# Moving the copy of the values from VectorE's row of maxima to a row of its own on GpSimd

## The diff under test

VectorE's copy of a quad's values into `VX`, which stood in the middle of its 66 maxima, is taken out. GpSimd makes the same eight copies, one after the other in a row at the end of its program of the attention: the first three as soon as its work before is done, each later one when the sums that last read its slot are finished. The row on GpSimd is unrolled, with constants to wait for; in VectorE's loop the address of the copy and the count that it waited for came from a register.

```diff
@@ pool @@
         nc.gpsimd.tensor_tensor(xb[:], x[:], env.half_bproj.unsqueeze(1).broadcast_to([P, NT, C]), ALU.add).then_inc(xb_ready, 1)
+        g.wait_ge(ones_ready, SLOTS)
+        g.wait_ge(proj_out, 8)
+        for q in range(NQUAD):
+            if q >= SLOTS:
+                g.wait_ge(prob_free, (q - SLOTS + 1) * STEPS + 2)
+            nc.gpsimd.tensor_copy(VX[q % SLOTS][:, :, :, 0:D], vq[:, q, :, :].rearrange("p k (h d) -> p k h d", d=D))\
+                .then_inc(v_ready, 1)
@@ dve, largest @@
             for k in ks:
-                if k == HALVES // 2:
-
-                    if used:
-                        v.wait_ge(prob_free, (q - 1) * STEPS + 2)
-                    nc.vector.tensor_scalar(VX[slot][:, :, :, 0:D],
-                                            vq[:, bass.ds(q, 1), :, :].rearrange("p o k (h d) -> p (o k) h d", d=D),
-                                            1.0, None, ALU.mult).then_inc(v_ready, 1)
                 col, half = turn_of(k)
                 v.wait_ge(score_ready, q * HALVES + k + 1)
                 nc.vector.reduce_max(mx[:, half, col:col + 1], score[k % 3], AX_X).then_inc(score_free, 1)
```

## What the kernel has to compute

```python
logits = jnp.einsum('bqhd,bkhd->bhqk', q * scale, k)     # 16 heads of size 8, 1024 tokens, batch 2

def masked_attn(tok_mask):
    key_mask = jnp.concatenate([jnp.ones((Bx, REG), bool), tok_mask], axis=1)
    l = jnp.where(key_mask[:, None, None, :], logits, -jnp.inf)
    a = jax.nn.softmax(l, axis=-1)
    return jnp.einsum('bhqk,bkhd->bqhd', a, v)
x_pos = masked_attn(pos)
x_neg = masked_attn(~pos)
reg_out = (x_pos[:, :REG] + x_neg[:, :REG]) * 0.5
tok_out = jnp.where(pos[:, :, None, None], x_pos[:, REG:], x_neg[:, REG:])
...
return out @ W_proj + b_proj
```

## Where the time went without the edit

| what | value |
|---|---|
| time, median of three runs | 2097.97 us (2094.54 to 2099.62) |
| the profiled execution: its own time, its span | 2098.79 us, 2097.1 us |
| busy TensorE, VectorE, ScalarE, GpSimd | 1785.3, 1339.2, 921.6, 402.8 us |
| chain that ended last, by engine | TensorE 44%, VectorE 29%, GpSimd 11%, issue 9%, ScalarE 3%, DMA 2% |
| chain, the line of the maxima (L546) | 19% of the span |
| first attention's loops, 98 to 350 us: busy VectorE, TensorE, ScalarE, GpSimd | 228.09, 230.24, 169.00, 0.00 of 252 us |
| second attention's loops, 780 to 1180 us: the same | 334.20, 369.36, 274.45, 0.00 of 400 us |

### Its profile

How to read it: one execution, slowest core, us unless ns; L and a number is a source line. 1 busy time by engine, 2 the same in 40 slices (tenths; PEclk the granted TensorE clock), 3 DMA queues, 4 the chain that set the end, 5 groups by cost and what they waited for, 6 DMA issues and landing times.

```text
span 2097.1 us, 34056 instructions
## 1 busy us (share of the span) xinstructions
PE 1785.3 (85%) x11839; PEld 986.9 (47%) x11839; DVE 1339.2 (64%) x2433; ACT 921.6 (44%) x1571; POOL 402.8 (19%) x210
## 2 busy tenths in 40 slices
PE   3699899996976429998999799997779999979998
PEld 2122222233444301222222467775268888857776
DVE  4698889934565849998996321115589999831112
ACT  4047777783300312777777534342212222234443
POOL 3100000000033120000000000000099999700000
PEclk8579999998976756999999889998899999979999
DMA  5200101000000022110010000000021111000000
GB/s 168 100 23 34 43 34 41 25 12 13 0 0 0 4 91 80 40 37 34 34 43 12 31 11 20 10 20 0 3 101 61 60 43 61 1 21 20 20 20 20
DMA packets 45789, 72.93 MB, mean 35 GB/s; under 512 B 6958, under 2 KB 21320, under 8 KB 45640
## 3 DMA queue, kind: packets, MB, share of 16 engines
q1 hardware_dynamic: 44760, 70.44, 10.1%
q10 hardware_dynamic: 880, 0.56, 0.1%
HBM read 46.29 MB, written 16.26 MB: 30 GB/s over the span
## 4 chain that ended last, share of the span: by engine, by line
PE 44%; DVE 29%; POOL 11%; issue 9%; ACT 3%; DMA 2%; DVEq 0%; ACTq 0%; POOLq 0%; PEldq 0%
DVE attn_mx L546 19%; PE ps L1302 11%; POOL ssm_inj L1430 11%; PE ps L1294 11%; PE ps L688 5%; PE ps L661 4%; PE ps L1090 2%; PE ps L676 2%; ACT attn_prob L434 1%; DVE ssm_hst L1515 1%; PE ps L114 1%; DVE rwkv_state L980 1%; PE ps L1035 1%; DMA attn_KX<-attn_MR 1%; PE ps L716 1%
## 5 line engine op out<-in xcount | busy, mean ns | idle before, releaser
L546 DVE TENSOR_REDUCE attn_mx<-ps 128x1 f32<-128x512 f32 x1056 | 639.4, 683 | 73.8 <-PE ps L661 73.8
L434 ACT ACTIVATE attn_prob<-ps 128x686 f32<-128x686 f32 x768 | 527.0, 742 | 252.2 <-PE ps L676 251.9
L661 PE MATMUL ps<-attn_KX,attn_QX 64*128 64x512 bf16 x1024 | 372.8, 425 | 53.3 <-DMA attn_KX<-attn_MR 36.4
L1430 POOL TENSOR_TENSOR ssm_inj<-ssm_X,ssm_Br 128x1024 f32<-128x1024 f32 x128 | 300.4, 2387 | 67.5 <-DMA ssm_Br<-ssm_BD 67.5
L1264 DVE SCALAR_TENSOR_TENSOR x<-ps,moe_gate_e,x 128x128 f32<-128x128 f32 x256 | 72.1, 344 | 374.6 <-PE ps L1302 374.6
L1515 DVE TENSOR_TENSOR_SCAN ssm_hst<-ps,ssm_inj 128x1024 f32<-128x1024 f32 x128 | 293.2, 2291 | 22.3 <-POOL ssm_inj L1430 15.1
L688 PE MATMUL ps<-attn_prob,attn_VX 128*32 128x343 f32 x3072 | 305.6, 470 | 1.0 <-ACT attn_prob L434 1.0
L676 PE MATMUL ps<-attn_QX,attn_KX 64*128 64x343 bf16 x1536 | 263.2, 317 | 19.7 <-ACT attn_prob L434 11.2
L1209 ACT ACTIVATE moe_hid<-ps,moe_b 128x512 f32<-128x512 f32 x256 | 175.9, 687 | 235.9 <-PE ps L1294 235.9
L661 PEld LDWEIGHTS ps<-attn_KX,attn_QX 64*128 64x128 bf16 x1024 | 93.9, 94 | 384.3 <-DVE attn_mx L546 326.5
L1591 PEld LDWEIGHTS ps<-ssm_w_z,ssm_hst 128*128 128x128 f32 x2048 | 237.4, 193 | 60.7 <-DVE ssm_hst L1515 33.2
(11 more groups left out here) (296 smaller groups left out, 1183.6 us busy)
## 6 DMA issues: line engine op xcount, KB each, us to landing
ssm_Br<-ssm_BD SPq DMA_DIRECT2D x32, 512.0 KB, 4.7
attn_A<-attn_ast SPq DMA_DIRECT2D x16, 514.5 KB, 3.8
moe_W<-L_ffn_w SPq DMA_DIRECT2D x32, 256.0 KB, 3.0
attn_QX<-attn_QS SPq DMA_DIRECT2D x32, 255.8 KB
attn_KX<-attn_KS SPq DMA_DIRECT2D x32, 248.0 KB
attn_QS<-attn_qp SPq DMA_DIRECT2D x24, 264.0 KB, 4.0
attn_KS<-attn_kp SPq DMA_DIRECT2D x24, 256.0 KB, 3.5
x<-L_attn_x SPq DMA_DIRECT2D x4, 256.0 KB, 5.0
```

The costliest lines, as they stand in the source:

```text
L434: nc.scalar.activation(prob[n % PR][:, :, :], ps[:, 2 * (n % 2):2 * (n % 2) + 2, 0:QC], ACT.Exp)\
L546: nc.vector.reduce_max(mx[:, half, col:col + 1], score[k % 3], AX_X).then_inc(score_free, 1)
L661: last = nc.tensor.matmul(score[k % 3], QX[slot][side(head), head, tile * P:(tile + 1) * P], KX[slot][side(head), head // 2, half * BANK:( ...
L1430: nc.gpsimd.tensor_tensor(inj[i % DT][:], X[:, d, cols], Br[n % RB][:, cols], ALU.mult).then_inc(inj_ready, 1)
```

## Measured

The changed kernel took 2091.89 us (median of 20 runs, 2090.25 to 2094.4); the kernel before took 2094.56 us over 20 runs (2091.82 to 2099.62).

What follows compares the result with a forecast made beforehand. The prediction took VectorE's row of maxima to bound the attention loops. Sixteen copies at about 0.19 us, 3.0 us in all, came off 2098.0 us with nothing added for GpSimd, giving 2095.0 us, range 2089 to 2100 us.

Steps and rivals of the forecast that it cites:

- The bound: Middle of a quad: VectorE's maxima hold the chain of waits for 87% of the time; TensorE stops at full score banks.
- The size: VectorE's row of maxima: each copy taken out saves about 0.19 us, 16 of them 3.0 us; 4.5 us at full duration.
- The cost on GpSimd: GpSimd, idle in these loops: a copy of 256 elements takes about 0.56 us there, and TensorE should never wait for it.
- The way to the other side: GpSimd's copies stop VectorE at the SBUF: 9 us added against 3.0 us saved, about 2104 us; slower by over 0.3%: 0.06.

## Review

### Why the prediction was right, and where an estimate missed

The main cause of the 2.7 us: each of the 16 copies, one for each quad (four heads, eight quads in each of two attentions), had held up VectorE's row of maxima for 0.20 us, and that row paces the attention loops. Without the copy a steady quad takes 43.97 us instead of 44.17 us, and 16 such steps are 3.0 to 3.2 us.

- **The bound.** The prediction said that VectorE's maxima bound the middle of a quad and that TensorE stands at full score banks, so that what leaves the row comes back in full. It held in the steady quads: with three copies put back into the row, at other places of it, the quad grew by 0.60 us, 0.20 us each, and the kernel took 1.0034 of the time before. Five of the sixteen quads changed by other amounts in the one pair of traces, and in them VectorE also waited for TensorE for other lengths of time, so the 16 steps are carried over from the steady quads.
- **The size.** The prediction took the cost of a copy from the rhythm of the maxima around it, 0.19 us or 3.0 us in all, and not from its duration. Measured were 0.20 us for each copy and 2.7 us for the whole (1.5 to 4.2 us). The copy's duration of 282 ns, 4.5 us in all, would have been too much, as the next maximum starts 0.20 us after the copy does. The forecast of 2095.0 us lies 3.1 us above the measured 2091.89 us although the gain was close: it was subtracted from 2098.0 us, a median of three runs, and the median of 20 runs of the kernel before is 2094.56 us.
- **The wait and the register** that went with the copy had no term in the sum, and need none: copies with a fixed address and no wait cost the same 0.20 us.
- **The cost on GpSimd.** The prediction estimated 0.56 us for a copy there, from an addition of 2048 elements in 4482 ns; it takes 0.395 us. The estimate scaled an operation with two inputs to one with a single input. It changed nothing, since the copies run two quads ahead of their use and no row of the waits has TensorE waiting for them. Operations of 2048 elements with two inputs take 4482 ns on GpSimd and 2292 ns on VectorE here, 1.96 times as long; the copy, with one input, takes 395 against 282 ns, 1.4 times. The Trainium skill's "GPSIMD Engine Reference", in its section "Engine selection", puts GpSimd at about half of VectorE's speed for two inputs and near line rate for one. These numbers agree for two inputs, and the copy lies nearer to line rate than to half.
- **The way to the other side.** The prediction gave a small chance to GpSimd's copies holding up VectorE, about 2104 us. For the maxima this does not happen: with 40 copies for each quad on GpSimd, 18 us beside the maxima of a 44 us quad, the quad stayed at 43.96 us. A hold-up of this kind does exist, however: beside the same copies of VectorE's twelve small operations on SBUF that stood there (six in each attention) eleven took longer, ten of them 0.42 to 0.43 us instead of 0.18 to 0.20 us, and the twelfth, which had started ahead of the copy, kept its time while the copy took 0.45 us. The Trainium skill's "SBUF — State Buffer", in the section "Who interferes with whom", says that VectorE shares one pair of SBUF ports with GpSimd as an exclusive lock, which `tensor_reduce` never takes on trn2, while an operation with two SBUF inputs contends with a GpSimd instruction that reads SBUF, and a `tensor_scalar` in a two-port mode takes the lock. These traces agree: the maximum took 678 ns with 40 copies for each quad on GpSimd and with none there, and a small operation that started behind a copy took mostly 0.24 us more. Three of the six small operations have two SBUF inputs and three are a `tensor_scalar`; in which mode these ran no trace shows, but they were held up alike. In the changed kernel none of the small operations was longer than before, as the copies fall beside maxima.

The gain is not GpSimd's doing. With the copy left on VectorE and moved behind the write of the turned maxima, where VectorE waits for TensorE, the quad is as short, 43.96 us. That kernel's whole time, 0.9994 of before (0.9984 to 1.0005), is too unsharp to say the same by itself.

### What to carry to other kernels

A small instruction in the row of the engine that paces a loop costs the shift that it gives the row, read from the rhythm with and without it (0.20 us here), not its duration (0.28 us); the same instruction in a place where that engine waits cost nothing here (43.96 us for the quad, with it or without it), so look for such a gap before moving work to another engine. Where an effect is near the spread of the runs (0.14% here), a period that repeats in the trace, such as one loop's turn, tells kernels apart that the whole time leaves undecided. Work moved to GpSimd is not always free for VectorE: here its copies left the maxima, which read PSUM, at their time and held up short operations on SBUF, so see what stands beside it.

### What the runs showed of the hardware that was not expected

Beside a row of GpSimd copies of 0.40 us, VectorE's operations of 128x33 on SBUF took 0.42 to 0.43 us instead of 0.18 to 0.20 us, some of them with a single input, while VectorE's maxima of 128x512 from PSUM kept their time (66 of them in 39.55 us with and without). Which engine started first decided: the one operation that started ahead of a copy kept 0.19 us, and that copy took 0.45 us. A GpSimd copy of 128x256 takes only 1.4 times as long as VectorE's, 395 against 282 ns.
